# TensorE products without readers in a gated linear attention and expert kernel

### What does this kernel compute?

```python
# attention part, h = layernorm(x) * w + b
gk = log_sigmoid(h @ gk_w1 @ gk_w2 + gk_b2) / 16
S_t = exp(gk_t)[..., None] * S_(t-1) + k_t[..., None] * v_t[..., None, :]
o_t = einsum('bhk,bhkv->bhv', q_t, S_t)
o = rms(o) * silu(g)
x = x + o @ Wo
x1 = layernorm(x0 + x + gelu(layernorm(x) @ W1 + b1) @ W2 + b2)
# expert part: two best of eight by softmax, the higher index of the two wins
for i in range(8):
    wi = wf[:, i:i + 1]
    y = relu(x1 * wi @ w1[i] + b1[i]) @ w2[i] + b2[i]
    out = where(wi > 0, y, out)
x = layernorm(x1 + out)
```

### What was edited?

A helper of TensorE's program, `keep_busy`, makes bf16 products of `ones` with `ones` (512 columns, by a broadcast) into a bank of PSUM that holds nothing needed at the time. No instruction reads them. Seven stand ahead of the first wait for the weights, eight more in the fold, 22 ahead of the first `turn`, and 19 between the turns of slots 6 to 10 and before slot 24. The fill of `ones` becomes VectorE's first instruction and signals a new semaphore.

```diff
+        ones_ready = sem("ones_ready")
...
+            def keep_busy(to, n):
+                for _ in range(n):
+                    pe.matmul(to[:, :], ones[:, :], ones[:, :].unsqueeze(1).to_broadcast([P, 4, P]), start=True, stop=True)
+
+            pe.wait_ge(ones_ready, 1)
+            keep_busy(bank[6], 7)
             pe.wait_ge(packed_ld, 16)
             pe.wait_ge(ident_ld, 16)
...
             pe.matmul(bank[2][:, 0:KD], gk1t[:, :], gk2[:, :], start=True, stop=True).then_inc(wz_done, 1)
+            keep_busy(bank[6], 3)
             pe.wait_ge(wl_ready, 2)
...
             bias_products()
+            keep_busy(bank[6], 2)
             transpose_x(0)
             transpose_x(1)
+            keep_busy(bank[6], 3)
             project_v(0)
...
             logits(14)
+            keep_busy(bank[1], 22)
             turn(0)
...
             turn(6)
+            keep_busy(bank[5], 3)
             turn(7)
             back(4)
             hidden(6)
+            keep_busy(bank[5], 1)
             turn(8)
             hidden(7)
             turn(9)
+            keep_busy(bank[5], 5)
             back(5)
             turn(10)
+            keep_busy(bank[5], 2)
             back(6)
...
             back(21)
+            keep_busy(bank[5], 8)
             turn(24)
...
+            dve.memset(ones[:, :], 1.0).then_inc(ones_ready, 1)
             dve.memset(eps[:, :], EPS).then_inc(eps_ready, 1)
...
-            dve.memset(ones[:, :], 1.0)
             dve.memset(w_gate[:, :, :, :], 0.0).then_inc(constants_ready, 1)
```

### What does the profiler show before the change?

The page is one execution under the profiler, slowest core; times in us unless marked ns, Lnnn a source line. Parts: engine busy times, 40 slices in busy tenths (PEclk is TensorE's granted clock), DMA queues, the critical chain, the costliest instruction groups (busy, mean ns, idle before and its releaser), DMA issues.

```text
span 445.0 us, 10570 instructions
## 1 busy us (share of the span) xinstructions
PE 395.4 (89%) x2806; PEld 311.5 (70%) x2806; DVE 368.7 (83%) x1216; ACT 344.2 (77%) x980; POOL 325.1 (73%) x299
## 2 busy tenths in 40 slices
PE   5998899899998887999999994979997999999983
PEld 3654555555555554567878783868997999999983
DVE  6479999999999998857889987686885788788784
ACT  2676999999998898988899883775874777767762
POOL 2067899999999997957027666567672788888866
PEclk9999999999999999999999997796998999999998
DMA  7165766665766544160001154464664878867800
GB/s 222 32 146 142 178 155 152 158 148 133 171 145 149 133 119 118 40 198 2 1 14 63 61 170 140 136 176 143 193 204 133 253 224 227 226 186 214 226 32 27
DMA packets 44378, 62.20 MB, mean 140 GB/s; under 512 B 6670, under 2 KB 29713, under 8 KB 42400
## 3 DMA queue, kind: packets, MB, share of 16 engines
q1 hardware_dynamic: 39712, 52.20, 45.2%
q0 software_dynamic: 4320, 8.93, 5.4%
q10 hardware_dynamic: 288, 0.41, 0.3%
HBM read 47.99 MB, written 13.97 MB: 139 GB/s over the span
## 4 chain that ended last, share of the span: by engine, by line
PE 36%; POOL 30%; issue 13%; DMA 8%; DVE 6%; ACT 5%; POOLq 0%; ACTq 0%; DVEq 0%; SPq 0%
POOL states L2637 13%; PE bank L761 10%; PE bank L745 9%; DMA expert_regions<-row_buffers,row_i 6%; PE bank L371 4%; PE bank L395 3%; POOL o_scale L2649 3%; POOL x_sb L2655 3%; POOL expert_regions L596 3%; POOL out_rows L942 3%; POOL row_buffers L2628 3%; POOL slab L2643 2%; PE bank L1129 2%; PE bank L408 1%; DVE h2t L909 1%
## 5 line engine op out<-in xcount | busy, mean ns | idle before, releaser
L596 POOL DMA_INDIRECT expert_regions<-row_buffers,row_i x64 | 61.6, 962 | 46.3 <-ACT row_buffers L461 25.2
L942 POOL DMA_INDIRECT out_rows<-h2t x71 | 70.4, 992 | 23.3 <-issue 14.2
L761 PE MATMUL bank<-ew,h2t 128*128 x568 | 78.7, 283 | 6.5 <-DVE h2t L893 6.4
L745 PE MATMUL bank<-h2t,slab 128*128 128x128 f32 x568 | 79.8, 286 | 0.5 <-ACT h2t L779 0.5
L761 PEld LDWEIGHTS bank<-ew,h2t 128*128 128x128 f32 x568 | 71.3, 197 | 8.7 <-issue 8.5
L2637 POOL TENSOR_TENSOR states<-states,queries 128x1024 f32<-128x1024 f32 x32 | 75.2, 2373 | 2.8 <-DVE states L2232 2.8
L745 PEld LDWEIGHTS bank<-h2t,slab 128*128 128x128 f32 x568 | 72.5, 200 | 1.7 <-issue 1.0
L2232 DVE TENSOR_TENSOR_SCAN states<-bank,kv 128x512 f32<-128x512 f32 x64 | 72.9, 1203 | 0.3 <-ACT bank L1583 0.2
L884 DVE TENSOR_SCALAR h2t<-bank,slab 128x128 f32<-128x128 f32 x142 | 43.0, 348 | 6.8 <-PE bank L745 6.4
L786 ACT ACTIVATE h2t<-bank,slab 128x128 f32<-128x128 f32 x142 | 43.8, 362 | 5.4 <-PE bank L745 3.4
L779 ACT ACTIVATE h2t<-bank 128x128 f32<-128x128 f32 x71 | 19.6, 276 | 30.7 <-PE bank L751 29.9
(11 more groups left out here) (216 smaller groups left out, 897.8 us busy)
## 6 DMA issues: line engine op xcount, KB each, us to landing
slab<-in_slabs SPq DMA_DIRECT2D x71, 258.0 KB
kv<-values_by_head SPq DMA_DIRECT2D x30, 512.0 KB, 5.6
h2t<-expert_regions SPq DMA_DIRECT2D x71, 72.0 KB, 3.1
x_sb<-in_x SPq DMA_DIRECT2D x32, 128.0 KB, 6.0
values_by_head<-row_buffers SPq DMA_DIRECT2D x15, 256.0 KB, 2.1
out_rows<-h2t POOLq DMA_INDIRECT x71
expert_regions<-row_buffers,row_i POOLq DMA_INDIRECT x64, 2.3
expert_regions<-pad_record SPq DMA_DIRECT2D x9, 72.0 KB, 3.1
```

The costliest lines, as they stand in the source:

```text
L596: pool.indirect_dma_start(out=regions, out_offset=bass.IndirectOffsetOnAxis(ap=row_i[:, q, g:g + 1].bitcast(U32), axis=0), in_=rec[:, ring ...
L745: ins = pe.matmul(to[:, at:at + P], slab[:, item % SLABS_C, c * P:(c + 1) * P], c_xwt[:, s, :], start=True, stop=True)
L761: ins = pe.matmul(bank[7][:, 0:D], c_ht[:, s, c * P:(c + 1) * P], ew2[:, bass.ds(e * HC + c * D, D)], start=(c == 0), stop=(c == HC - 1 an ...
L942: pool.indirect_dma_start(out=out, out_offset=bass.IndirectOffsetOnAxis(ap=rc[:, q, D + 1:D + 2].bitcast(U32), axis=0), in_=c_y[:, item % ...
```

### What were the times without the change?

| what | value |
| --- | --- |
| time, median of 3 runs | 447.26 us (444.86 to 447.8) |
| profiled execution, its own time | 446.81 us |
| span of the profiled execution | 445.0 us |
| mean granted TensorE clock | 0.972 |
| TensorE products busy | 395.4 us (89%) |
| VectorE busy | 368.7 us (83%) |
| ScalarE busy | 344.2 us (77%) |
| GpSimd busy | 325.1 us (73%) |

### What was expected?

Bound by chains through TensorE while it runs slowly. 2 us at the start, 2 around 277 to 308 and 1 after 340 make 5 to 6 us off 447.3; expected 441.5 us, range 437 to 446.5.

### Did it help?

New time over old: 0.9919, so faster.

The changed kernel takes 443.15 us (median of 7 runs, 442.37 to 446.78) against 447.26 us. The ratio is 0.9919 with a 95% interval of 0.9896 to 0.9943, a gain of 3.6 us by the ratio (0.0081 x 447.26).

What follows compares the result with a forecast made beforehand.

Steps and rivals of the forecast that it cites:

- the likeliest class: Whole kernel: faster by over 1%, chance 0.60, against 0.35 for within 1% and 0.05 for slower.
- The sum for the slots: Expert slots: 2 us for 277 to 280 and 301 to 308 us together, plus 1 us after 340.
- the part up to the last expert scatter: Around 277 to 280 and 301 to 308 us: 2 us taken for both, as GpSimd's scatters are nearly back to back.
- what follows: After 340 us: a saving of 1.4 us, of which 1 was taken.
- its two pieces: Expert slots: 1.2 us around 277 to 280 us and, by the chain, 2.9 us around 301 to 308.
- the 2 us at the start: Start: up to 3.6 of 7.25 us, 2 taken, since the clock rises late and later waits absorb part.
- most added products lie in holes: Seven before 4.59 us, 22 from 272.2 to about 277, 11 from 294 to 301, eight in the hole before 340.
- The feared case: First expert turn: the 22 products run at 1.2 GHz for some 10 us, pushing it to about 282; 451 us.

### Why was the prediction right in the slots and wrong at the start?

The measured 443.15 us lies inside the forecast range of 437 to 446.5 us, near the forecast of 441.5. The gain is 3.6 us (0.8%) where 5 to 6 were summed, so the likeliest class, faster by over 1%, did not come. The spread of single runs is wide beside the gain: of 17 runs of the changed kernel in two sets, four lie above 446.5 us.

**The main cause of the gain is TensorE's clock in the early expert slots.** With only the 41 added products of the slots the kernel took 445.3 us against 447.08 (ratio 0.9958, 0.9932 to 0.9985), and the stretch from the last pair of the attention phase to the end took 256.2 us against 259.3, the same as with the whole change (256.3 in one execution, 257.5 in another). The granted clock read 1.00 from 274 to 278 and from 302 to 306 us, where it had been 0.50, the 1.2 GHz level, after TensorE had been nearly idle. With all 56 products in their places but only one column wide the kernel took 447.79 us (ratio 1.0010) and the clock stood at 0.50 from 278 to 282 us again. So it is neither the order nor the moved fill.

**The sum for the slots was right where they stand alone.** The forecast took 2 us for the part up to the last expert scatter and 1 for what follows. The time from the last pair to the last scatter went from 149.0 to 147.0 us with the slots' products alone, and the rest from 110.3 to 109.2. The eight products ahead of slot 24 make 0.8 of the latter: without them the rest took 110.0 us. A second execution of the whole change came to 147.9 and 109.6, so these are readings of single traces. The forecast had also cut the first part down from the 4.1 us of its two pieces, because GpSimd's scatters are nearly back to back. That held. From 301 us to the last scatter GpSimd issues scatter after scatter with 0.3 us between; all that was left there for faster products to take away was one wait of 1.48 us for normed rows at 316.78 us, and with the slots' products alone it is gone (0.31 us). That is 1.2 of the 2.0 us; the rest had been gained by the scatter at 301.54 us, which came 115.8 us after the last pair and with the slots' products alone 114.9. That the wait went by the clock alone is not shown: with only the seven products ahead of the weights it was gone too, though the clock fell near 305 us there.

**The step that failed is the 2 us at the start.** The forecast said that most added products lie in holes, and priced those of the fold at nothing. Three groups of them, eight products, stand on the chain: in the changed kernel's trace they took 1.39 + 0.45 + 0.65 = 2.49 us of it, where the hole before them had been 0.75 us. The faster work behind them had to pay for the 1.74 us first. In that trace TensorE was fast from about 9.9 us, and the first z and q products came 1.1 us earlier (13.24 against 14.36). In another run of the same instructions up to 270 us (the start's products alone), TensorE was fast at 5.3 us, slow again from about 8 to 14, and paid for two of the groups at the slow pace, 1.01 and 1.38 us; the same products came 0.8 us late, and the kernel took 448.07 us, ratio 1.0006 (0.9972 to 1.0040). With only the seven products ahead of the weights, none of which is on the path, it took 447.22 us, ratio 1.0005 (0.9975 to 1.0035).

In a second execution of the whole change TensorE was slow until about 16.6 us, and the z and q products came 2.2 us late. So the start gave 1.1 us in one trace and cost 0.8 and 2.2 in two others, by when the clock rose, and alone its median is nothing. Nor is a lead of 1.1 us in one trace above the spread: GpSimd's first state product started between 28.44 and 29.55 us in the four traces without working products at the start, and at 27.33, 29.25 and 30.75 in the three with all 15. The Trainium skill, in "TensorE: Matmul & The Clock Gate", section "What's actually happening", says of the rise that it is "run-variable" and depends on where the clock gate stands when the kernel starts; these traces agree that it varies, with 9.9 us in one, 14.2 in another and 16.6 in a third, but do not show on what it depends.

**The feared case did not come.** The forecast's strongest way to a slower kernel was that the clock falls all the same and the 22 products run at half speed in front of the first turn, for some 10 us. They took 4.91 us, 0.22 each, where the forecast had allowed 0.28. In the changed kernel's trace the first turn started at 279.71 us, 0.2 us after ScalarE had its rows ready (279.49); with the slots' products less the eight ahead of slot 24, TensorE waited 0.96 us between the 22 and the turn.

**What the traces do not settle.** The two parts measured alone give 1.9 us and nothing, the whole 3.6. A second set of the whole change gave a ratio of 0.9915, or 0.9942 by the median of all ten. The intervals overlap, so whether the start adds something beside the slots' products that it does not show alone remains open. So does the reason why the clock falls in some executions in the attention phase, near 60 and 170 us: the changed kernel's profiled execution had two such falls and lost 4.1 us between the first and the fifteenth pair (from 1.1 early to 2.96 late), which is why its span equals that of the kernel before. Ahead of the first of the two TensorE waited 2.24 us where it had waited 0.67, so the longer wait has a share in that loss beside the slow products behind it. The added products are not needed for it: with them one column wide the clock fell near 60 us as well, and with those of the slots alone, none of which runs before 270 us, it fell near 181.

### What carries over to other kernels?

Idle holes of TensorE cost twice here, once as holes and once through the slow products behind them. Products that nobody reads paid where the hole is waited for anyway and work at the lower clock followed on the path: 41 of them in such holes took 3.1 us out of a stretch of 259 in one trace, and the kernel became 0.4% faster. On the path, as in the fold at the start, they were work like any other and cost as much as they returned; and what an engine gains ahead of another that is busy without a break comes through only as far as that one had waits.

### What did the runs show of the hardware?

In the profiles of the kernel before and of the changed one the granted clock says 1.00 from the very start, while the same products ran at half pace there: before, the value projection took 1.87 us and later 1.13. Only the durations of known products tell the clock there. Where a fall is on record at the start, as with the start's products alone (0.50 from 8 to 12 us), records and durations agree. The Trainium skill warns in the same page, section "Seeing it yourself", that the clock gate's trace events have been seen to be unreliable and should be checked against something else; these two traces bear that out for the start.

The same hole does not always bring the clock down. Near 168 us TensorE waits 1.76 us in the changed kernel and 1.77 in the kernel before; in the first the clock fell to half some 1 us after the hole, and the gate products behind it took 3.62 us, in the second it stayed and they took 1.99. Nor do the added products always hold it up: behind the eight ahead of slot 24 TensorE waited 2.23 us in one execution of the changed kernel, and the clock stayed; in another it waited 2.42 us there, and the clock fell near 341 us. Runs of one kernel differ by 5 us (444.58 to 449.43 in 35 runs of the kernel before), and the slower ones have the lower mean granted clock: 0.964 in the slowest, 0.977 to 0.982 in the eight under 445.4 us. So a trace of one execution has to be compared by stretches before its span is.
